# Selective-scan stage: rows of B and C by loads from DRAM, 1024-column products on VectorE, the sum over the states by TensorE in PSUM

### Which function is being tuned?

```
xs, z  = split(x @ in_proj_w)                   # 256 channels each
xc     = silu(causal_conv4(xs) + conv_b)
dt_in, B, C = split(xc @ x_proj_w)              # 8, 16 and 16 columns
dt     = softplus(dt_in @ dt_w + dt_b)
h[n]   = exp(-exp(A_log)[:, n] * dt) * h[n] of the token before + dt * B[:, n] * xc
y      = sum over n of C[:, n] * h[n]  +  D * xc
out    = (y * silu(z)) @ ssm_out_w
```

### What does the change do?

- B and C are copied once (32 x 512, no three copies, no split) and stored by SP into a DRAM scratch; then for each state SP loads the rows B[n] and C[n] from there, broadcast to all 128 partitions (128 x 2 x 512 f32, 512 KB), into one of three buffers. The bf16 row matmuls, `pick3` and the DVE split go.
- Both products and the scan work on both halves at once, 1024 columns. The decay of the first token of the second half is held at zero, so one scan covers both halves. A product `drive(n + 2)` is issued right behind `m(n)`; the h buffers are three of 128x1024.
- The sum over the states is made by PE: for each state two f32 matmuls with the identity as weights add the 128x512 products into banks 5 and 6, behind two matmuls with diag(D) that begin the sum. POOL has no state-space work but zeroing. At the end DVE multiplies the two banks by silu(z) in one instruction.
- The softplus works on 1024 columns at a time (one Exp and one Ln for a block in place of two each).
- The state space takes 40 steps for a block, and two of them in each round that holds a "weights" turn (`go.units = 2`), so a block has 45 steps to hand in attention's 35 rounds.
- The tail's normalised tiles share memory with those of the norms before.

```diff
+def units(line, go):
+    while True:
+        for _ in range(go.units):
+            if next(line, "end") == "end":
+                return
+        yield
...
             for turn, (kind, n) in enumerate(attention_turns(i)):
+                go.units = 2 if kind == "weights" else 1
...
+def state_space_sp(C, Z, bc_dram):
+    sp = C.nc.sync
+    for b in range(NB):
+        sp.wait_ge(*Z.act.at(b, "bc"))
+        sp.dma_start(bc_dram[b].rearrange("k n s -> (k n) s"), Z.bc[:, :]).then_inc(*Z.stored.up())
+        sp.wait_ge(*Z.stored.now())
+        for n in range(DS):
+            rows, (sem, value) = Z.rows_of(b, n)
+            if b * DS + n >= Z.N_ROWS:
+                old_b, old_n = (b, n - Z.N_ROWS) if n >= Z.N_ROWS else (b - 1, n - Z.N_ROWS + DS)
+                sp.wait_ge(*Z.dve.at(old_b, f"m{old_n}"))
+            sp.dma_start(rows[:, :, :], bc_dram[b, :, n, :].partition_broadcast(P)).then_inc(sem, 16)
...
+        pe.wait_ge(*Z.act.at(b, "dt1"))
+        for m in range(DB):
+            pe.matmul((b5, b6)[m][:, :], w["skip"][:, m, :], Z.xc[:, m, :], start=True, stop=False, skip_group_check=True)
+        yield
+        def add(n):
+            pe.wait_ge(*Z.dve.at(b, f"m{n}"))
+            for m in range(DB):
+                t = pe.matmul((b5, b6)[m][:, :], w["ident"][:, :], Z.h_of(b, n)[:, m, :], start=False, stop=(n == DS - 1), skip_group_check=True)
+            t.then_inc(Z.pe.give(b, f"y{n}"), 1)
         for n in range(DS):
             if n:
+                add(n - 1)
+            yield
+            yield
+        add(DS - 1)
...
+        def drive(n):
+            rows, loaded = Z.rows_of(b, n)
+            dve.wait_ge(*loaded)
+            if n >= Z.N_H:
+                dve.wait_ge(*Z.pe.at(b, f"y{n - Z.N_H}"))
+            elif b:
+                dve.wait_ge(*Z.pe.at(b - 1, f"y{DS - Z.N_H + n}"))
+            dve.tensor_tensor(Z.h_of(b, n)[:, :, :], rows[:, 0, :].unsqueeze(1).to_broadcast([P, DB, S]), Z.dtx[:, :, :],
+                              ALU.mult).then_inc(sig(f"d{n}"), 1)
...
+        for n in range(DS):
+            h = Z.h_of(b, n)
+            dve.wait_ge(*Z.act.at(b, f"a{n}_1"))
+            dve.wait_ge(*was(f"d{n}"))
+            flat = flat2(h[:, :, :])
+            dve.tensor_tensor_scan(flat, flat2(Z.da[n % 2][:, :, :]), flat, 0.0, ALU.mult, ALU.add).then_inc(sig(f"s{n}"), 1)
+            yield
+            rows, _ = Z.rows_of(b, n)
+            dve.wait_ge(*was(f"s{n}"))
+            dve.tensor_tensor(h[:, :, :], rows[:, 1, :].unsqueeze(1).to_broadcast([P, DB, S]), h[:, :, :], ALU.mult).then_inc(sig(f"m{n}"), 1)
+            if n + 2 < DS:
+                drive(n + 2)
+            yield
+        dve.wait_ge(*Z.pe.at(b, f"y{DS - 1}"))
...
-                pool.tensor_tensor(Z.y[:, m, :], Z.y[:, m, :], Z.h[(2 * n + m) % 4][:, :], ALU.add).then_inc(Z.pool.give(b, f"y{n}_{m}"), 1)
```

More of the change, by code:

```diff
@@ L2061, in layer1_weights @@
     act, dve = nc.scalar, nc.vector
-    ready = C.steps("prep1", ["a", "m", "neg", "add", "inv", "ow", "ob", "rest", "slot", "ssm"])
+    ready = C.steps("prep1", ["a", "m", "neg", "add", "inv", "ow", "ob", "rest", "slot", "skip0", "skip1", "ssm"])
     act.wait_ge(*loads.now())
@@ L2495, in attention_pool @@
                 slots_of(t + 1)
-            for _ in attention_turns(i):
+            for kind, _ in attention_turns(i):
+                go.units = 2 if kind == "weights" else 1
                 yield
@@ L2526, in __init__ @@
+        self.h = [sb(f"ss_h{i}", [P, DB, S]) for i in range(self.N_H)]
+        self.rows = [sb(f"ss_rows{i}", [P, 2, S]) for i in range(self.N_ROWS)]
         self.y = sb("ss_y", [P, DB, S])
         self.zeroed = C.loads("ss_zeroed")
-        self.pe = C.steps("ss_matmuls", ["x0", "x1", "z0", "z1", "di", "bc", "dt0", "dt1"] + sum([[f"B{n}", f"C{n}"] for n in range(DS)], []))
-        self.act = C.steps("ss_activations", ["raw0", "silu0", "raw1", "silu1", "sz0", "sz1", "di", "bc", "dt0", "e0", "l0", "dt1", "e1", "l1"]
+        self.stored = C.loads("ss_bc_stored")
@@ L2530, in __init__ @@
+        self.rows_in = [C.loads(f"ss_rows_in{i}") for i in range(self.N_ROWS)]
+        self.pe = C.steps("ss_matmuls", ["x0", "x1", "z0", "z1", "di", "bc", "dt0", "dt1"] + [f"y{n}" for n in range(DS)])
+        self.act = C.steps("ss_activations", ["raw0", "raw1", "silu0", "silu1", "sz0", "sz1", "di", "bc", "dt0", "dt1", "e", "l"]
                            + sum([[f"a{n}_0", f"a{n}_1"] for n in range(DS)], []))
[L2531 to L2534, removed]
@@ L2535, in __init__, with h_of, rows_of @@
-        self.pool = C.steps("ss_sums", ["y0", "y1"] + sum([[f"y{n}_0", f"y{n}_1"] for n in range(DS)], []))
+        self.dve = C.steps("ss_vectors", self.CONV + ["abs", "dt", "dtx", "d0", "d1"]
+                           + sum([[f"s{n}", f"m{n}"] + ([f"d{n + 2}"] if n + 2 < DS else []) for n in range(DS)], []) + ["f"])
+    def h_of(self, b, n):
+        return self.h[(b * DS + n) % self.N_H]
+    def rows_of(self, b, n):
+        at = b * DS + n
+        i = at % self.N_ROWS
+        return self.rows[i], (self.rows_in[i].sem, 16 * (at // self.N_ROWS + 1))
@@ L2615, in state_space_act @@
         act.wait_ge(*Z.pe.at(b, "bc"))
-        act.activation(Z.bc[:, :], b6[0:6 * DS, :], ACT.Copy).then_inc(Z.act.give(b, "bc"), 1)
-        yield
+        if b:
+            act.wait_ge(Z.stored.sem, 16 * b)
+        act.activation(Z.bc[:, :], b6[0:2 * DS, :], ACT.Copy).then_inc(Z.act.give(b, "bc"), 1)
         yield
@@ L2723, in state_space_dve @@
-        for m in range(DB):
-            dve.wait_ge(*Z.pool.at(b, f"y{DS - 1}_{m}"))
-            dve.tensor_tensor(Z.y[:, m, :], Z.y[:, m, :], Z.sz[:, m, :], ALU.mult).then_inc(sig(f"f{m}"), 1)
-        go.scanned = b
-def state_space_pool(C, A, Z, T, go):
-    pool, w = C.nc.gpsimd, C.w
-    for buf in Z.raw:
+        yield
+        dve.wait_ge(*Z.act.at(b, "dt1"))
+        dve.scalar_tensor_tensor(out=Z.dtx[:, :, :], in0=Z.dt[:, :, :], scalar=-1.0, in1=Z.dt[:, :, :], op0=ALU.mult, op1=ALU.min).then_inc(sig("abs"), 1)
```

196 lines of the change are left out of this document (70 added, 126 removed).

### What did one profiled run look like?

One profiled execution on the slowest core, in us unless ns is written; L12 is line 12 of the kernel. 1 busy time (PEld: TensorE's weight loads), 2 busy tenths in 40 slices (PEclk: granted clock), 3 DMA queues, 4 the chain that ended last, 5 costly groups with the idle time before them and its releaser, 6 DMA issues.

```text
span 5071.8 us, 134037 instructions
## 1 busy us (share of the span) xinstructions
PE 3776.8 (74%) x60154; PEld 2898.2 (57%) x60154; DVE 2788.1 (55%) x4939; ACT 1820.8 (36%) x2940; POOL 1456.7 (29%) x1396
## 2 busy tenths in 40 slices
PE   6888888888888888889899991166666666666342
PEld 4777777787777778778788881123323333333121
DVE  5354453545445354543355553477958769778812
ACT  2333233333423333332466661034342443343311
POOL 2221313222131322213444435222313213223322
PEclk7999998999999999999899996577776777777566
DMA  5340000000000000000544441000000000000011
GB/s 191 120 138 24 24 23 22 21 11 20 16 16 15 13 14 9 18 7 14 186 155 154 155 135 36 13 1 1 1 1 1 1 1 1 1 1 1 0 69 52
DMA packets 165196, 212.96 MB, mean 42 GB/s; under 512 B 82120, under 2 KB 143952, under 8 KB 158224
## 3 DMA queue, kind: packets, MB, share of 16 engines
q0 software_dynamic: 22992, 107.78, 6.4%
q1 hardware_dynamic: 98160, 43.65, 3.2%
q10 hardware_dynamic: 43472, 52.96, 3.1%
HBM read 146.43 MB, written 69.97 MB: 43 GB/s over the span
## 4 chain that ended last, share of the span: by engine, by line
PE 19%; issue 17%; DVE 7%; POOL 6%; ACT 2%; DMA 1%; SPq 0%; another core or an unknown queue 0%; POOLq 0%; DVEq 0%; ACTq 0%
PE psum L1787 5%; PE psum L1794 3%; POOL ss_y L2750 2%; PE psum L1814 1%; PE psum L1800 1%; PE psum L1778 1%; POOL e_h L1971 1%; DVE at_mx L2445 1%; PE psum L2320 1%; PE psum L3143 1%; PE psum L2323 1%; ACT at_pt L2394 1%; POOL routed L3216 1%; POOL hg L3226 1%; DVE ss_h L2719 1%
## 5 line engine op out<-in xcount | busy, mean ns | idle before, releaser
L2750 POOL TENSOR_TENSOR ss_y<-ss_y,ss_h 128x512 f32<-128x512 f32 x256 | 319.4, 1269 | 921.1 <-DVE ss_h L2719 921.1
L873 DVE TENSOR_TENSOR sd_z<-psum,sd_z 128x512 f32<-128x512 f32 x320 | 219.1, 689 | 406.4 <-PE psum L741 406.4
L2713 DVE TENSOR_TENSOR_SCAN ss_h<-ss_da,ss_h 128x512 f32<-128x512 f32 x256 | 330.2, 1330 | 10.6 <-ACT ss_da L2633 9.5
L920 POOL TENSOR_TENSOR sd_z<-id,s_up 128x512 f32<-128x512 f32 x64 | 81.4, 1272 | 841.2 <-DVE s_up L879 840.6
L1787 PE MATMUL psum<-e_h,e_mid_w 128*128 128x256 f32 x1248 | 284.1, 381 | 1.0 <-DMA e_mid_w<-table_mid,r_table_i 1.0
L1787 PEld LDWEIGHTS psum<-e_h,e_mid_w 128*128 128x128 f32 x1248 | 238.4, 191 | 34.4 <-issue 1.7
L1182 POOL TENSOR_TENSOR out_sq<-st_h 128x512 f32<-128x512 f32 x64 | 66.6, 1041 | 649.8 <-PE psum L1114 387.9
L741 PE MATMUL psum<-s_low,s_up 64*64 64x64 f32 x6144 | 226.4, 226 | 27.6 <-DVE sd_z L873 22.3
L741 PE MATMUL psum<-sd_z,s_do 64*64 64x64 f32 x6144 | 221.7, 226 | 26.7 <-ACT s_do L822 26.1
L741 PEld LDWEIGHTS psum<-sd_z,s_do 64*64 64x64 f32 x6144 | 204.0, 141 | 60.0 <-issue 31.6
L2394 ACT ACTIVATE at_pt<-psum 128x512 f32<-128x512 f32 x320 | 165.2, 602 | 193.6 <-PE psum L2323 193.3
(11 more groups left out here) (477 smaller groups left out, 9996.4 us busy)
## 6 DMA issues: line engine op xcount, KB each, us to landing
answered<-ce_zeros ACTq DMA_DIRECT2D x19, 1024.0 KB, 5.2
routed<-ce_zeros ACTq DMA_DIRECT2D x16, 1024.0 KB, 9.2
st_eg<-gate_scratch SPq DMA_DIRECT2D x128, 128.0 KB, 5.3
table_mid<-in_t_mid ACTq DMA_DIRECT2D x4, 1536.0 KB, 8.0
m_w<-in_m_w SPq DMA_DIRECT2D x2, 2048.0 KB
table_down<-in_t_down ACTq DMA_DIRECT2D x1, 2560.0 KB, 12.1
g_x<-in_x SPq DMA_DIRECT2D x8, 256.0 KB, 6.0
xn_scratch<-g_xn_tok SPq DMA_DIRECT2D x8, 256.0 KB, 5.5
```

Source lines behind the costliest of these rows:

```text
L873: dve.tensor_tensor(d.z[:, :, :], bank[:, :].rearrange("p (a t) -> p a t", a=NP), d.z[:, :, :], ALU.add).then_inc(T.dve.give(r, name), 1)
L2713: dve.tensor_tensor_scan(h, Z.da[(2 * n + m) % 4][:, :], h, 0.0, ALU.mult, ALU.add).then_inc(sig(f"s{n}_{m}"), 1)
L2750: pool.tensor_tensor(Z.y[:, m, :], Z.y[:, m, :], Z.h[(2 * n + m) % 4][:, :], ALU.add).then_inc(Z.pool.give(b, f"y{n}_{m}"), 1)
```

### How long did it take before?

| | |
|---|---|
| median of 3 runs | 5071.59 us (5070.81 to 5074.75) |
| the profiled execution | 5073.88 us, span 5071.8 us |
| busy over the span | PE 74%, DVE 55%, ACT 36%, POOL 29% |
| the stage under study | 3285 to 4842 us: 1557 us |
| DVE busy in it | 1196.3 us |
| PE busy in it | 987.3 us |
| POOL busy in it | 399.3 us |

### What was expected?

DVE's work while the states run and the chain at each block's head set the stage. Work -103, Exp and Ln -10, waits for rows -37, clock +32 make -118: 5073.9 to 4956 us, range 4865 to 5085.

### What happened to the run time?

The edit saved 3.6% of the run time.

The change makes the kernel faster: 4893.45 us (4888.25 to 4896.61) against 5073.17, a ratio of 0.9643 (95%: 0.9627 to 0.966), 180 us less. The forecast was 118 less. The profiled execution took 4894.07 us with a span of 4892.3. From here a stage runs from 10 us before the first `at_x` to 30 us behind the last multiplication by silu(z), so that kernels compare: 1555.6 us before (DVE busy 1195.8, idle 359.8), 1378.8 after. The stage holds 177 of the 180.

A forecast was written before the change was run, and what follows sets the result against it.

The forecast's parts named there:

- Scans, products, split, softplus: DVE's work in the state space: scans -37 us, products -13, the split gone -30, softplus lines -4.
- POOL's pressure: DVE instructions stretched beside POOL's additions: selection's compare L3003 -19 us; other small lines up to -25, outside the sum.
- I add up DVE's work and its idle time rather than rounds: Whole stage: 1196 us work plus 361 idle become 1093 plus 346, 1439 in all, 118 less.
- The waits that the forecast named: DVE's waits in the state space: products for PE's rows, -37 us; softplus for Exp and Ln, -10.
- Exp and Ln: DVE's 46.1 us wait at the softplus, twice a block: a quarter saved, -10 us (0 to -23).
- The clock's +32: First weights turn of each tile (32) starts at PE's low clock, 1 us each: +32 us (0 to +150).
- more comes back: Rival, 0.20: other slowed lines -25, rest of half the Exp and Ln wait -13, no clock penalty -32: 4886 us.
- PE bound: Rival, 0.14: PE's additions at the low clock make weights rounds the bound, 5090 us up.
- Rows late: Rival, 0.12: row loads delay the 80 weights rounds, 4964 us at 5.3 us a load to 5092 at 6.9.
- No change: Rival, 0.06: the work that goes isn't on the path; hand-overs between PE, ACT and DVE set the rounds: 5074 us.
- lose their immunity: Products moved from PSUM to SBUF contend with POOL's remaining 32 of L2469: 33 us if each hits, 4989.
- feared growth: Chain at the head of a block, 67 us, might grow, since it now holds a store and a load.

The follow-up runs named there:

- the two parts tried alone and together: Kernel before without GpSimd's additions: 5002.04 us; with two state-space steps in each weights round: 5062.19 us; with both: 4973.61 us, 0.9807.

### Why the prediction came out as it did

The sign, the account of DVE's work and the wide range were right; the account of its idle time was not. The size was too small by 62 us, and the likeliest range (4900 to 5010) ended 7 us short. Of the 59 us that the stage fell further, 31 lie in DVE's work and 28 in its idle time.

- **Scans, products, split, softplus** were sized well: -35.4 (forecast -37), -11.7 (-13), -29.8 (-30), -3.8 (-4), by the groups of DVE before and after. Scans of 2.283 us and products of 1.22 are what the slopes gave (2.29, 1.23).
- **POOL's pressure** is the main mis-sized term of DVE's work. The compare gave 18 (forecast 19), but the lines left out of the sum gave 35 (134 less the 99 of the lines just named): 10.6 and 15.0 at two small lines of the selection, 5.7 at the last product, the rest at smaller ones. The forecast had them as -25 for the lower end only. Taking the additions out of before makes the term plain: 90 us of DVE's work, 71 of the run.
- **"I add up DVE's work and its idle time rather than rounds"** is the step that failed. Idle time did not carry over. Packing the rounds brought nothing that could be told in the kernel before, and 80 in the kernel after, with the same work. The waits that the forecast named did less than it said: products -17 (forecast -37, since 13.9 for the h ring take their place), Exp and Ln -2 (-10). The maxima's -42 was in no term; undoing the two steps brings it back, the clock does not. Other waits that no term names rose: 33 at the head (58.6 to 92.0), 37 in the tail (13.9 and 2.5 to 30.8 and 23.0), 17 ahead of the last multiplication. That the idle total still came within 28 us is in part luck.
- **The clock's +32** was too high. All but 16 columns of PE's additions cost 9 us, with intervals that overlap, so what they cost is not told from nothing. PE holds the higher clock as the rival "more comes back" said: 0.85, and 0.73 with all but 16 columns of the additions gone. The Trainium skill (TensorE: Matmul & The Clock Gate, Part 1) says that the throttle is the idle state and sustained activity lifts it; the trace agrees.
- **The rivals.** "More comes back" gave 4886, and 4893 came, by two of its three parts; the third, the rest of the Exp and Ln wait, didn't come. That it came so near is in part luck: the maxima's -42 is in neither account, and made up for products and Exp and Ln that gave 28 less than the sum says. "PE bound" is near: doubled additions cost 134, about half of it at the place the forecast named, the h ring. "Rows late" needed a load of 6.7 us; the median is 4.9, and without the third buffer the price is 544. "No change" is out. The products do lose their immunity, but against at_qs it costs 128 x (1247 - 1219 ns) = 4 us, not 33.
- **The heads** shrank from 66.8 to 43.1, where the forecast feared growth; yet its largest wait, 92.0, stands where the split's and the first softplus step's 28.6 + 30.0 stood, and the tail adds to it: moving the tail by 8 rounds took 21 of the 92.0.
- **Two readings.** In the earlier trace rows PE is the busy engine for 24 slices, not 28; nothing in the sum rests on it. And 3.05 us for the scans and four products of 0.68 make 5.77, not 5.35, because neighbours overlap in the trace (a pair of scans runs to 4758.39, the next product starts at 4758.31); that DVE's work fills the 5.35 is right.

What stays open: the two parts tried alone and together bring 100 of the 180. The other 80 came only with the rest (rows by loads, one softplus, the sum on PE, 1024 columns), which was not taken apart; the traces give 44 of DVE's work and 36 of its idle time for it. The 44 are in the main the split, the products and the softplus (29.8 + 11.7 + 3.8), but the split alone was worth nothing in the kernel with rows from PE, and which part of the rest turns this work and the 36 of idle time into time is not shown.

### What carries over to other kernels?

Work taken off an engine counts only where that engine, not its neighbour, ends the wait: 27 us of split were worth nothing while DVE waited for scores. The same rounds packed denser were worth nothing that could be told, 28 or 80 us, depending on what else stood in them. When a second engine is taken off a shared memory, list every line of the first with a spread between median and longest, the smallest instructions too. Look at the heads of blocks last: here, once the states were dense, moving two hand-overs by a round and the tail by eight brought 49 us without taking off any work.

### What did the runs show of the hardware?

- Beside GpSimd's additions, put back into the kernel after, a tensor_scalar of 15 columns takes up to 1243 ns (shortest 141, median 174), while the reduction of 15 columns right behind it stays between 168 and 170.
- Either side can pay for the contention. In the kernel before, GpSimd's additions take 1257 to 1302 ns, and VectorE's scans 1330 in the mean, 1209 with the additions taken out. With the additions back in the kernel after, GpSimd's addition goes from 1259 at best to a median of 2177, and VectorE's scan from a median of 2283 to 2784, while the C product keeps its median of 1225 (longest 2121).
- More work on TensorE was nearly free here (9 us of 4893, with intervals that overlap): 180 us more of additions raised the stage's granted clock from 0.73 to 0.85, between its levels of 1.2 and 2.4 GHz, and attention's matmul L2330 fell from a mean of 859 to 734 ns.
